# Loading an adjacency matrix in half-width units of 128 rows, with five units turned ahead

## What was changed

A unit was 64 rows by all 4096 columns: each partition took two pieces of 1024 columns (4 KB). It becomes 128 rows by 2048 columns: each partition takes four pieces of 512 columns (2 KB). The unit keeps its 1 MB. The first four units of a superstep now hold the columns of its steps 0 to 3, and the last four those of steps 4 to 7, so a superstep waits for four units ahead of step 0 and for the other four ahead of step 4. Five units instead of eight are converted and turned in the preamble, eight instead of twelve are loaded before the two queues take over, and step r converts and turns unit r + 5. One transpose of 128 x 512 words takes the place of two of 128 x 256.

```diff
-    ACT_HALVES = {0: 2, 3: 4, 5: 5, 7: 6}
+    ACT_HALVES = {0: 2, 3: 4}
...
-    FIRST = 8 + RING
+    FIRST = 2 * RING
+    LEAD_UNITS = 5
...
-    AHEAD = 16 + DIVIDE + RING
-    FULL = C - -(-AHEAD // 8)
+    AHEAD = 8 + DIVIDE + LEAD_UNITS + RING
     ADDED, STORED = AHEAD + 2, AHEAD + 3
+    FULL = C - -(-STORED // 8)
...
-    adj_q = adj.rearrange("(h i c a k) (q j) -> c k h q a i j", h=2, i=2, c=C, a=B, k=K, q=Q)
+    adj_q = adj.rearrange("(i c a k) (q e j) -> c e k q a i j", i=Q, c=C, a=B, k=K, q=Q, e=2)
...
-        raw = sb("raw", [P, RING, 2, 1024], i32)
+        raw = sb("raw", [P, RING, Q, 512], i32)
...
             for h in range(FIRST):
                 if h >= RING:
                     sp.wait_ge(*converted(h - RING))
-                load(h, h // 8, h % 8 // 2, h % 2, QUADRANTS)
+                load(h, 0, h // K, h % K, QUADRANTS)
...
                         sp.wait_ge(raw_converted, 8 * m + (r - RING))
-                        load(r, m + r // 8, r % 8 // 2, r % 2, SP_PART)
+                        load(r, m + r // 8, r % 8 // K, r % K, SP_PART)
...
-            convert(7)
             spread_s(3)
...
                 def bytes_of(m, r, first=False):
-                    if r < RING and first:
-                        act.wait_ge(raw_in[r % RING], 3 * FILL)
+                    u = r + LEAD_UNITS
+                    if u < FIRST and first:
+                        act.wait_ge(raw_in[u % RING], 2 * FILL)
                     else:
-                        act.wait_ge(raw_in[r % RING], m * FILL + (FILL // 2 * (r // RING) + 3 * FILL))
-                        act.wait_ge(raw_by_pool[r % RING], m * FILL + FILL // 2 * (r // RING))
-                    act.wait_ge(halves_turned, 8 * m + (r + 5))
+                        act.wait_ge(raw_in[u % RING], m * FILL + (FILL // 2 * (u // RING - 1) + 2 * FILL))
+                        act.wait_ge(raw_by_pool[u % RING], m * FILL + FILL // 2 * (u // RING - 1))
+                    act.wait_ge(halves_turned, 8 * m + (u - RING + 1))
...
-                    step(C - 2, r, turn=r < 8)
+                    step(C - 2, r)
...
-            at_v = AT[:].rearrange("p x c (k q a) -> p x k q c a", k=K, q=Q)
-            def turn(parity, r):
-                for i in range(2):
-                    last = V.transpose(at_v[:, parity, r // 2, 2 * (r % 2) + i],
-                                       adj8[:, r % RING, 1024 * i:1024 * i + 1024].bitcast(u32)
-                                       .rearrange("p (c b) -> p c b", c=C))
-                last.then_inc(halves_turned, 1)
+            at_v = AT[:].rearrange("p x (e c) (k q a) -> p x e k q c a", e=2, k=K, q=Q)
+            def turn(parity, u):
+                V.transpose(at_v[:, parity, u // K, u % K],
+                            adj8[:, u % RING, :].bitcast(u32).rearrange("p (i c b) -> p i c b", i=Q, c=K)
+                            ).then_inc(halves_turned, 1)
...
-            dve.wait_ge(*converted(5))
-            turn(0, 5)
...
-            dve.wait_ge(*converted(6))
-            turn(0, 6)
...
-            dve.wait_ge(*converted(7))
-            turn(0, 7)
-            dve.wait_ge(halves_turned, 8)
+            dve.wait_ge(halves_turned, K)
...
                 def turn_next(m, parity, r):
-                    if r == 8:
-                        dve.wait_ge(masks_ready, 8 * m + 8)
-                    dve.wait_ge(raw_converted, 8 * m + (r + 8))
-                    turn((parity + r // 8 + 1) % 2, r % 8)
+                    u = r + LEAD_UNITS
+                    if u % K == 0 and not (isinstance(m, int) and m == 0):
+                        dve.wait_ge(masks_ready, 8 * m + (u - 12))
+                    dve.wait_ge(raw_converted, 8 * m + u)
+                    turn((parity + u // 8) % 2, u % 8)
...
-                    if c == 0:
-                        dve.wait_ge(halves_turned, 8 * ss + 8)
+                    if c % K == 0:
+                        dve.wait_ge(halves_turned, 8 * ss + (c + K))
```

More of the change, by code:

```diff
@@ L225, in _, with load @@
                                  x_v[q, :, 2 * i:2 * i + 2, :]).then_inc(x_in[i], 16)
-            def load(h, c, k, pair, part):
+            def load(u, ss, e, k, part):
                 for q in part:
-                    sp.dma_start(raw[B * q:B * q + B, h % RING], adj_q[c, k, pair, q]).then_inc(raw_in[h % RING], 16)
+                    sp.dma_start(raw[B * q:B * q + B, u % RING], adj_q[ss, e, k, q]).then_inc(raw_in[u % RING], 16)
             for h in range(FIRST):
@@ L267, in _ @@
                 for i in range(RING):
-                    sp.wait_ge(raw_in[i], FILL * 3)
+                    sp.wait_ge(raw_in[i], FILL * 2)
                 sp.sem_inc(g_out_stored, 16)
@@ L359, in bytes_of @@
                 def bytes_of(m, r, first=False):
-                    if r < RING and first:
-                        act.wait_ge(raw_in[r % RING], 3 * FILL)
-                    else:
-                        act.wait_ge(raw_in[r % RING], m * FILL + (FILL // 2 * (r // RING) + 3 * FILL))
-                        act.wait_ge(raw_by_pool[r % RING], m * FILL + FILL // 2 * (r // RING))
-                    act.wait_ge(halves_turned, 8 * m + (r + 5))
+                    u = r + LEAD_UNITS
+                    if u < FIRST and first:
+                        act.wait_ge(raw_in[u % RING], 2 * FILL)
+                    else:
+                        act.wait_ge(raw_in[u % RING], m * FILL + (FILL // 2 * (u // RING - 1) + 2 * FILL))
+                        act.wait_ge(raw_by_pool[u % RING], m * FILL + FILL // 2 * (u // RING - 1))
+                    act.wait_ge(halves_turned, 8 * m + (u - RING + 1))
                     act.sem_inc(act_gate, 1)
-                    nc.scalar.activation(adj8[:, r % RING, :], raw[:, r % RING].rearrange("p s j -> p (s j)"),
+                    nc.scalar.activation(adj8[:, u % RING, :], raw[:, u % RING].rearrange("p s j -> p (s j)"),
                                          ACT.Sign, saturate=False).then_inc(raw_converted, 1)
@@ L387, in step @@
                     if turn and r != EVICT:
-                        bytes_of(m, r - lag, first=build and r - lag < RING)
+                        bytes_of(m, r - lag, first=build)
                     act.wait_ge(steps_used, 8 * m + (r + 1))
@@ L723, in _ @@
                             divide(m - 1)
-                        step(m, m % 2, r, turned=m < C - 2 or r < 8)
+                        step(m, m % 2, r)
                 for r in range(LEAD, 8):
@@ L730, in _ @@
             with dve.Else():
-                dve.wait_ge(halves_turned, 8)
+                dve.wait_ge(halves_turned, LEAD_UNITS)
                 dve.wait_ge(tables_hi_ready, 1)
@@ L795, in loads @@
                             pool.dma_start(raw[B * q:B * q + B, r % RING],
-                                           adj_q[m + r // 8, r % 8 // 2, r % 2, q]).then_inc(raw_by_pool[r % RING], 16)
+                                           adj_q[m + r // 8, r % 8 // K, r % K, q]).then_inc(raw_by_pool[r % RING], 16)
                 def residual(m):
```

## The computation

```python
h = relu(layernorm(x))
H = h @ W_w.T + W_b
e = (H @ a_src)[:, None] + (H @ a_dst)[None, :] + a_b
e = where(adj == 0, -inf, e)
e = where(e >= 0, e, 0.2 * e)
out = x + softmax(e, axis=1) @ H
```

## Baseline

| | before |
|---|---|
| median of 3 runs | 328.44 us (326.06 to 331.04) |
| profiled execution | 326.95 us, span 325.2 us |
| TensorE busy | 268.4 us (83%) |
| VectorE busy | 275.1 us (85%) |
| ScalarE busy | 236.3 us (73%) |
| GpSimd busy | 85.0 us (26%) |
| DMA | 71.62 MB in 23456 packets, mean 220 GB/s |

### Profiler output for the unedited kernel

The page is one execution under the profiler, slowest core; times in us unless marked ns, Lnnn a source line. Parts: engine busy times, 40 slices in busy tenths (PEclk is TensorE's granted clock), DMA queues, the critical chain, the costliest instruction groups (busy, mean ns, idle before and its releaser), DMA issues. The chain is left out here.

```text
span 325.2 us, 6989 instructions
## 1 busy us (share of the span) xinstructions
PE 268.4 (83%) x2230; PEld 225.7 (69%) x2230; DVE 275.1 (85%) x668; ACT 236.3 (73%) x282; POOL 85.0 (26%) x148
## 2 busy tenths in 40 slices
PE   0725976867678998999999899999998999999950
PEld 0723862756557876888888678887887788888840
DVE  3869783989999879999998899999979999999450
ACT  3063778999997979797997879788879899454020
POOL 0045000112121325143532443243426212002020
PEclk9985995989999999999999999999999999999995
DMA  7999999698898999999999999999999993000101
GB/s 194 246 248 245 240 234 258 169 232 205 208 215 179 239 305 310 309 255 296 309 298 254 299 291 278 255 286 288 287 297 295 303 292 109 13 0 0 32 4 33
DMA packets 23456, 71.62 MB, mean 220 GB/s; under 512 B 4880, under 2 KB 5008, under 8 KB 23440
## 3 DMA queue, kind: packets, MB, share of 16 engines
q1 hardware_dynamic: 15120, 44.19, 51.8%
q0 software_dynamic: 8320, 27.27, 31.0%
HBM read 69.34 MB, written 2.10 MB: 220 GB/s over the span
## 5 line engine op out<-in xcount | busy, mean ns | idle before, releaser
L901 PE MATMUL ps<-BD,hi_mask 128*128 128x258 f16 x1024 | 231.5, 273 | 20.1 <-DVE hi_mask L584 16.7
L903 PE MATMUL ps<-BD,lo_mask 128*128 128x258 f16 x1024 | 231.6, 275 | 0.0
L901 PEld LDWEIGHTS ps<-BD,hi_mask 128*128 128x128 fp8e4 x1024 | 100.7, 98 | 39.5 <-issue 25.6
L368 ACT ACTIVATE adj<-raw 128x2048 fp8e4<-128x2048 int32 x56 | 105.7, 1901 | 16.2 <-DMA raw<-in_adj 15.1
L903 PEld LDWEIGHTS ps<-BD,lo_mask 128*128 128x128 fp8e4 x1024 | 100.1, 98 | 15.1
L795 POOL DMA_DIRECT2D raw<-in_adj x104 | 59.9, 578 | 162.9 <-ACT adj L368 158.8
L324 ACT ACTIVATE lo_mask<-s_bc,H 128x512 int8 (+1 forms) x96 | 77.0, 857 | 8.4 <-PE ps L903 8.3
L573 DVE TENSOR_SCALAR lo_mask<-s_bc,nt_col 128x512 uint8<-128x512 f32 (+1 forms) x160 | 73.2, 523 | 0.0
L581 DVE SCALAR_TENSOR_TENSOR lo_mask<-AT,lo_mask 128x512 uint32<-128x512 uint32 x64 | 45.4, 710 | 10.0 <-ACT lo_mask L324 9.2
L455 DVE STREAM_TRANSPOSE AT<-adj 128x256 uint32<-128x256 uint32 x128 | 48.6, 417 | 4.7 <-ACT adj L368 4.6
L584 DVE SCALAR_TENSOR_TENSOR hi_mask<-AT,lo_mask 128x512 uint32<-128x512 uint32 x64 | 44.6, 696 | 2.2
(11 more groups left out here) (91 smaller groups left out, 106.2 us busy)
## 6 DMA issues: line engine op xcount, KB each, us to landing
raw<-in_adj SPq DMA_DIRECT2D x152, 256.0 KB, 9.0
raw<-in_adj POOLq DMA_DIRECT2D x104, 256.0 KB, 9.6
x_sb<-in_x SPq DMA_DIRECT2D x16, 128.0 KB, 2.9
out<-res SPq DMA_DIRECT2D x32, 64.0 KB, 8.6
small<-in_weights SPq DMA_DIRECT2D x1, 132.5 KB, 2.3
```

The costliest lines, as they stand in the source:

```text
L368: nc.scalar.activation(adj8[:, r % RING, :], raw[:, r % RING].rearrange("p s j -> p (s j)"), ACT.Sign, saturate=False).then_inc(raw_conver ...
L901: T.matmul(ps[:, g, 0:2 * PAD], his[:, k, P * g:P * g + P], tables[:, K * c + k, 0], start=first, stop=final)
L903: last = T.matmul(ps[:, 4 + g, 0:2 * PAD], los[:, k, P * g:P * g + P], tables[:, K * c + k, 1], start=first, stop=final)
```

## Timing with the edit

Run time went up by 2.9%.

| | before | after |
|---|---|---|
| median | 327.25 us (4 runs, 325.99 to 331.04) | 337.63 us (4 runs, 336.12 to 337.90) |
| ratio | | 1.0287, 95% interval 1.023 to 1.034 |
| profiled execution | 326.95 us, span 325.2 | 337.44 us, span 335.6 |

Ratios here leave out runs that took over 1.5% more than the fastest of the same kernel, so a ratio can differ a little from the quotient of two medians.

The account below looks back on a forecast made before the run. It took the main loop to be bound by TensorE and the transfers, matched, with VectorE near its limit. 328.4 - 1.6 - 2 = 324.8, less 0.5 to 1 for VectorE, plus about 1 for the pieces: 325 us, range 317 to 335.

Parts of the forecast that it names:

- where the limit is: Main loop, 110 to 160 us: TensorE (busy 47.1 of 50 us) and the transfers (DMA share 1.03, 293 GB/s) are matched.
- the strongest way to the slower side: Loop: 2 KB pieces move 5% less on two queues, 0.18 us per remaining unit, 10 us, 335 us; slower by over 2%: 0.19.
- I expect the smaller pieces to cost nothing, or up to 3%: Two-queue loop: 2 KB instead of 4 KB pieces cost nothing or up to 3%; about 1 us in the sum.
- The preamble: Before the loop: three of eight conversions and turns move into it, so its first matmul comes near 55.5 instead of 59.35 us.
- exponentials freed from the conversion of unit 7: Preamble, ScalarE: without converting unit 7 first, the exponentials start about 1.6 us earlier.
- conversions 5 and 6: Preamble, ScalarE: some 1.9 us each between the activations that feed H; 2 us of them counted as exposed and saved.
- The shorter lead: Loop start: nine units instead of twelve are loaded, but each is wanted three steps later, so the loop keeps its pace.
- VectorE's part: Loop, VectorE: one transpose per unit instead of two saves an estimated 0.05 us a unit; 0.5 to 1 us in the sum.

## Afterwards

### Why the prediction was wrong

**The measured cause.** The kernel became 10.4 us slower because its adjacency comes in 2 KB pieces. With 4 KB pieces put back and everything else of the change left in place (the same work, with the adjacency entries in each other's places), the kernel took 325.6 us instead of 337.6, and from 110 to 260 us it moved 294 GB/s instead of 271. The rest of the change gained 2.3 us against the 327.9 us that the kernel before took beside that run. (The 4 KB pieces came from the old addresses too; size and address pattern were not separated.) The prediction was 325 us, and its range ended at 335, below the result.

**The right part: where the limit is.** It said that TensorE and the transfers are matched in the loop. From 110 us on they are, with little to spare: at 288 GB/s TensorE was busy 142.5 of 150 us; at 271 it was busy 135.4. The rates stand as 0.94, the busy times as 0.95. The prediction also named this as the strongest way to the slower side: 5% less rate would cost 10 us and give 335 us. The direction was right, and the closeness of 335 to the 337.6 measured is partly luck. The pieces alone took 7.8% off the rate (294 to 271) and cost 12.0 us; at 10 us for 5% this would be 16 us. The estimate charged all 56 later units, but from 65 to 110 us both kernels moved 211 GB/s with ScalarE busy 43.4 and 43.5 of 45 us, and lost nothing.

**The step that failed: "I expect the smaller pieces to cost nothing, or up to 3%".** The sum took 1 us for them; they cost 12.0 us. This rested on the load of the input x, 252 GB/s in 2 KB pieces, beside 241 GB/s for adjacency in 4 KB pieces, both on one queue. Three things were wrong with the comparison.

- The windows were not alike. The 241 GB/s were read over 25 us whose last slices had gaps (DMA digits down to 6), and the 252 GB/s over only 7 us. That same load of x, unchanged in all eight traces of this case, shows 234 to 263 GB/s over those 7 us.
- It did not set like against like. From 15 to 38 us both kernels load adjacency on SyncE's queue alone with full engines: 247 GB/s with 4 KB, 237 with 2 KB. Over all eight traces the same window shows 247, 247, 249 and 259 GB/s with 4 KB and 235, 237, 246 and 249 with 2 KB: some 3% less in the mean, but the ranges meet, and the gap is less than half of the 7.8% of the loop.

The kernel before and the kernel after, from 15 to 38 us:

```profile
DMA packets 1733, 5.69 MB, mean 247 GB/s; under 512 B 346, under 2 KB 346, under 8 KB 1732
```

```profile
DMA packets 2984, 5.45 MB, mean 237 GB/s; under 512 B 327, under 2 KB 327, under 8 KB 2983
```

- One queue is not two. In the loop SyncE's queue has 2 KB packets and GpSimd's still has 4 KB ones. SyncE's DMAs went from 9.3 to 11.9 us to landing, GpSimd's from 10.0 to 8.5, while each unit needs both halves. SyncE's small pieces alone (GpSimd's put back to 4 KB) gave 334.4 us, 8.8 us over 325.6; GpSimd's on top of them cost the other 3.2 us, although its packets stayed at 4 KB.

The Trainium skill, in "DMA: Bandwidth & Descriptors", section "Queues, rings and completion order", says that each DMA engine goes round the queues that have work and takes a whole packet from one before it goes on to the next. By that rule the queue with packets of half the size moves fewer bytes while both are busy, and the landings of 11.9 and 8.5 us agree.

A second test fits this in its times: giving GpSimd's queue 5/8 of the loads cost 8.6 us with 4 KB pieces (325.6 to 334.2 us), and with 2 KB pieces the median fell from 337.6 to 332.6. But the latter scattered from 327 to 346 us, and its trace shows no gain (270 GB/s, SyncE's DMAs still the later ones, 12.0 against 9.5 us). That the unequal turns of the queues make part of the 8.8 us is therefore argued and not shown, and how the 8.8 us divide between the turns and the packets' own time stays open.

**The preamble: counted 3.6 us, found 0.9.** The first matmul of the loop was to come near 55.5 us and came at 58.44 (59.35 before). The five traces with five units turned ahead have it at 58.1 to 59.6 us, the three with eight at 59.2, 59.4 and 62.0, so the gain is hardly above the scatter and far from 3.6. The prediction took 1.6 us for exponentials freed from the conversion of unit 7, and 2 us for those of units 5 and 6. The conversion of unit 7 did stand in the way of the exponentials, but they then waited 1.49 us for the factor instead, and started 1.04 us earlier (48.65 against 49.69). The 2 us counted for conversions 5 and 6 were not there. The reductions of H began no earlier than before, at 46.11 us against 45.41 (45.5 to 46.5 over the five traces, 45.4 to 46.3 over the three): ScalarE stood waiting for TensorE, 2.11 us before its work at 46.48, and had room for the conversions. The timeline of the kernel after:

```profile
46.11 0.21 DVE L564 TENSOR_REDUCE red<-H 128x1 f32<-128x32 f32 x1
...
46.48 0.69 ACT L306 ACTIVATE s_bc<-ps,bias_row 128x512 f32<-128x512 f32 x1 [2.11 <-PE ps L831]
...
48.65 0.35 ACT L332 ACTIVATE BD_col<-H,glob 128x32 f32<-128x32 f32 x1 [1.49 <-DVE glob L590]
...
58.44 0.27 PE L895 MATMUL ps<-BD,hi_mask 128*128 128x258 f16 x1 [0.54 <-DVE BD L615]
```

**The shorter lead: right that it costs nothing.** The prediction said that fewer units loaded ahead are made up for by each being wanted later. With eight units ahead put back and the 2 KB pieces kept, the kernel took 337.4 us against 337.6. The transfers' pause, 86 against 219 GB/s from 45 to 65 us, looks like a cause in the profile and is none: it is also in the run of 325.6 us (77 GB/s).

**VectorE's part: right in size.** One transpose of 128 x 512 words takes 0.703 us against 0.76 for the two, near the 0.05 us a unit that was estimated; 45.0 us busy against 48.6. What that is worth in time was not measured alone. With the preamble it lies within the 2.3 us by which the change without its small pieces beats the kernel before (325.6 against 327.9 us, ratio 0.995), where the prediction's terms other than the pieces add up to some 4.4 us.

### What to carry to other kernels

When the DMA engines are full and the compute engine just keeps up, a loss of transfer rate goes almost whole into the compute engine's time: here 7.8% less rate took 6.2% off TensorE's busy time in 150 us (144.3 to 135.4). So a change in the size of the contiguous pieces is the first thing to price. Price it on windows with full engines, the same data and the same queues, from more than one trace, and charge it only to the stretch in which the engines are full. Look at packets per DMA for each queue and at the landing of each: a unit is only there when the slower half is. In this kernel moving from equal shares to 5/8 on GpSimd's queue cost 8.6 us with equal packets. A visible pause of the transfers is a cause only if the run without it is faster.

### What the runs showed of the hardware

- The two queues form packets differently from the same pieces: for 256 KB in 2 KB pieces SyncE's queue has 128 data packets, GpSimd's 64.
- In this kernel SyncE's queue alone with full engines moves 247 to 259 GB/s in 4 KB packets (15 to 38 us, four traces) and 235 to 249 in 2 KB packets (four traces). From 110 to 260 us two queues of 4 KB packets move 288 to 294 GB/s with equal shares and 269 with shares of 3/8 (SyncE) and 5/8 (GpSimd). A full share of DMA time (1.03 to 1.05) stood beside 269 as well as 294 GB/s; it does not tell how many bytes could be moved. Nor is a packet's engine time its own cost alone: with the uneven split it rose 9% per MB on both queues at the same packet size.
- Filling GpSimd's 4 KB packets from two addresses instead of one cost 3.2 us of the kernel's time (334.4 to 337.6) beside SyncE's 2 KB packets. In the kernel before it cost up to 3.8 us (327.9 to 331.7), but there the loop of the traced run started 2.7 us late, before any such packet was loaded.
